# A convolution kernel with its state chain one slot ahead, its input groups one to a slot, and its matrices last in the fourth slot

**Trace summary.** One profiled execution on the slowest core, in us unless ns is written; L12 is line 12 of the kernel. 1 busy time (PEld: TensorE's weight loads), 2 busy tenths in 40 slices (PEclk: granted clock), 3 DMA queues, 4 the chain that ended last, 5 costly groups with the idle time before them and its releaser, 6 DMA issues.

```text
span 1786.3 us, 48909 instructions
## 1 busy us (share of the span) xinstructions
PE 1642.6 (92%) x12804; PEld 1573.5 (88%) x12804; DVE 1274.6 (71%) x3351; ACT 1365.2 (76%) x3605; POOL 1388.5 (78%) x2947
## 2 busy tenths in 40 slices
PE   3999999999999999999999999999999999999998
PEld 2889898888898898988988988988989889889888
DVE  6677776777776777767777767777677777677775
ACT  3777777778777777777777777777777777777776
POOL 4787787787788777878877887778788778878775
PEclk9999999999999999999999999999999999999999
DMA  2355555565455444545544554445455445545554
GB/s 88 117 183 167 179 175 176 179 174 176 167 185 181 170 173 177 184 162 185 177 174 161 189 186 161 182 171 182 161 186 184 165 167 185 183 161 185 171 180 155
DMA packets 81186, 306.60 MB, mean 172 GB/s; under 512 B 10897, under 2 KB 48402, under 8 KB 48530
## 3 DMA queue, kind: packets, MB, share of 16 engines
q1 hardware_dynamic: 81170, 306.42, 50.6%
HBM read 167.90 MB, written 138.48 MB: 172 GB/s over the span
## 4 chain that ended last, share of the span: by engine, by line
PE 24%; issue 21%; DVE 20%; POOL 15%; ACT 14%; DVEq 2%; DMA 2%; POOLq 1%; ACTq 1%; SPq 0%
PE ps_y L846 14%; POOL state_f L435 5%; ACT state_rotated L555 5%; DVE state_scaled L795 4%; PE ps_split L872 4%; DVE readout L723 4%; POOL state L440 4%; PE ps_old L846 2%; DVE u1lo L715 2%; ACT toeplitz_proj_k L516 2%; POOL readout_f L295 2%; POOL prod L291 2%; PE ps_new L846 2%; DVE u2lo L715 2%; DVE red L610 2%
## 5 line engine op out<-in xcount | busy, mean ns | idle before, releaser
L555 ACT ACTIVATE state_rotated<-state_f,lam 64x128 f32<-64x128 f32 x1536 | 614.6, 400 | 39.2
L435 POOL TENSOR_TENSOR state_f<-state_scaled,state_rotated 128x128 f32<-128x128 f32 x768 | 350.4, 471 | 242.8 <-DVE state_scaled L795 211.8
L440 POOL TENSOR_TENSOR state<-state_f,state 128x128 fp32r<-128x128 f32 x896 | 428.6, 497 | 104.4 <-ACT state L564 104.4
L846 PE MATMUL ps_y<-readout,state 128*128 128x256 f32 x2688 | 422.2, 288 | 1.7 <-POOL state L440 1.6
L564 ACT ACTIVATE state<-state_f 128x128 fp32r<-128x128 f32 x896 | 248.0, 306 | 202.4 <-POOL state_f L435 191.2
L846 PEld LDWEIGHTS ps_y<-readout,state 128*128 128x128 f32 x2688 | 371.1, 190 | 12.4 <-POOL state L440 2.2
L808 DVE COPY_PREDICATED x<-mask,ps_y 128x512 f32<-128x512 uint8 x508 | 373.6, 735 | 9.8 <-issue 3.5
L872 PE MATMUL ps_split<-ident,x 128*128 128x128 f32 x2048 | 312.6, 281 | 19.2 <-DVE toeplitz_proj_k L715 12.5
L872 PEld LDWEIGHTS ps_split<-ident,x 128*128 128x128 f32 x2048 | 218.6, 142 | 36.2 <-DVE toeplitz_proj_k L715 29.7
L846 PE MATMUL ps_y<-toeplitz_proj_k,u0hi 128*128 128x256 f32 (+1 forms) x1024 | 183.8, 272 | 0.8 <-DMA toeplitz_proj_k<-k_pad 0.8
L846 PE MATMUL ps_y<-toeplitz_proj_k,u3hi 128*128 128x256 f32 (+1 forms) x1024 | 183.4, 271 | 0.0
(11 more groups left out here) (172 smaller groups left out, 3696.9 us busy)
## 6 DMA issues: line engine op xcount, KB each, us to landing
x<-in_x SPq DMA_DIRECT2D x128, 1024.0 KB, 5.4
out<-x SPq DMA_DIRECT2D x127, 1024.0 KB, 4.4
toeplitz_proj_k<-k_pad SPq DMA_DIRECT2D x256, 128.0 KB, 4.1
k_pad<-toeplitz_proj_k SPq DMA_DIRECT2D x128, 32.0 KB, 2.0
out<-x SPq DMA_DIRECT2D x1, 640.0 KB, 4.6
out<-x SPq DMA_DIRECT2D x3, 128.0 KB, 2.2
c_in<-in_L_cond_C SPq DMA_DIRECT2D x1, 64.0 KB
k_pad<-zero SPq DMA_DIRECT2D x1, 64.0 KB, 11.4
```

Of the source, the lines that this page charges most:

```text
L435: eng.tensor_tensor(SF[:, p, :], Tr[:, p, :], Zr[:, p, :], ALU.add).then_inc(s_next, 1)
L440: eng.tensor_tensor(S[:, p, 1, :], SF[:, p, :], S[:, p, 0, :].bitcast(F32), ALU.subtract).then_inc(s_split, 1)
L555: eng.activation(Zr[half, p, :], SF[other, src, :], ACT.Copy, scale=lam[other, r, 1:2]).then_inc(rotated, 1)
L846: ins = eng.matmul(dst, lhs[i == 2], rhs[i == 1], start=first and i == 0, stop=i == 2, skip_group_check=True)
```

**Starting point.**

| | us | share of the span |
|---|---|---|
| profiled execution, its own time | 1788.03 | |
| span in its trace | 1786.3 | |
| TensorE matmuls busy | 1642.6 | 92% |
| ScalarE busy | 1365.2 | 76% |
| GpSimd busy | 1388.5 | 78% |
| VectorE busy | 1274.6 | 71% |
| DMA, packets' time over 16 engines | | 50.6% |

**Task.**

```python
B, H, L = 128, 128, 2048; N = 64
dtA = (-exp(log_A_real) + 1j * A_imag) * exp(log_dt)[:, None]          # H x N
Cs = C * (exp(dtA) - 1) / A
K = 2 * einsum('hn,hnl->hl', Cs, exp(dtA[:, :, None] * arange(L))).real # H x L
mask = arange(L) < length[:, None]
u = x * mask[:, None, :]
y = causal_convolution(u, K) + u * D[:, None]                           # by FFT in the reference
out = x + y * mask[:, None, :]
```

**Modification.** The state of a slot is made one slot earlier (`ahead`), and the old and new state of a slot are added, and split, by one instruction each over adjacent places (`made`). The readout of channel k + 3 is multiplied in the first slot and summed in the second of step k; the powers of channel k + 4 are multiplied in the third and summed in the fourth. Each slot has one input group, which TensorE takes at its start; before, the first slot had two and the fourth none. The readout is split in the third slot ahead of the input group, and the matrices group comes after the direct products of the fourth slot, where it came between the old and the new half.

```diff
-        INPUT_GROUPS = ((0, 1), (2,), (3,), ())
+        INPUT_GROUPS = ((0,), (1,), (2,), (3,))
+        def ahead(k, d):
+            if d == 3:
+                return [] if final(k) else [(k + 1, 0)]
+            return [(k, 0), (k, 1)] if first(k) and d == 0 else [(k, d + 1)]
+        def made(k, d):
+            p = [place(d, old) for old in handoffs(k, d)]
+            return slice(p[0], p[-1] + 1)
...
GpSimd, in step:
-                def next_state(d, old):
-                    n, p = rotation_no(k, d, old), place(d, old)
-                    eng.wait_ge(scaled, n + 1)
-                    eng.wait_ge(rotated, n * 2 + 2)
+                def next_states(k, d):
+                    p = slice(0, 1) if d == 0 else made(k, d)
+                    last = rotation_no(k, d, d == 0 or final(k))
+                    eng.wait_ge(scaled, last + 1)
+                    eng.wait_ge(rotated, last * 2 + 2)
                     eng.tensor_tensor(SF[:, p, :], Tr[:, p, :], Zr[:, p, :], ALU.add).then_inc(s_next, 1)
...
                 for d in range(4):
-                    for old in handoffs(k, d):
-                        if old or d > 0:
-                            next_state(d, old)
-                    next(generated, None)
-                    for old in handoffs(k, d):
-                        state_lo(d, old)
-                    if d < 2:
+                    for j, e in ahead(k, d):
+                        if handoffs(j, e) and not (first(j) and e == 0):
+                            next_states(j, e)
...
+                    if exists(k, 3) and d == 0:
+                        generated = readout(k + 3, (u + 3) % UNROLL, quad)
+                        next(generated)
+                    if exists(k, 4) and d == 2:
+                        eng.wait_ge(splits, PROLOGUE_GROUPS.index((True, 1)) + (SPLIT_CREDIT + 1) if first(k)
+                                    else group_no(k - 1, 4) + (SPLIT_CREDIT + 1))
+                        generated = powers(k + 4, u)
+                        next(generated)
+                    for j, e in ahead(k, d):
+                        if handoffs(j, e) and not (first(j) and e == 0):
+                            states_lo(j, e)
+                    if exists(k, 3) and d == 1:
                         next(generated, None)
-                    if d == 1:
-                        next(generated, None)
...
+                    if exists(k, 4) and d == 3:
+                        next(generated, None)
...
ScalarE, in step (VectorE's scale, k_lo_of, q_lo_of and u_lo are moved alike):
                 for d in range(4):
-                    for old in handoffs(k, d):
-                        if old or d > 0:
-                            rotate(d, old)
-                    if exists(k, 2):
-                        for g in INPUT_GROUPS[d]:
-                            split_hi(group_no(k, g), group_no(pk, g) % 2, u_hi(g, (u + 2) % UNROLL))
+                    for j, e in ahead(k, d):
+                        for old in handoffs(j, e):
+                            if old or e > 0:
+                                rotate(j, (u + (d == 3)) % UNROLL, e, old)
+                        if first(j) and e == 0:
+                            states_hi(j, e)
                     if d == 2 and exists(k, 3):
                         if not first(k):
                             eng.wait_ge(y_ready, y_no(k - 1, 3) + 1)
                         q_hi_of(k + 3, (u + 3) % UNROLL)
-                    for old in handoffs(k, d):
-                        state_hi(d, old)
+                    if exists(k, 2):
+                        for g in INPUT_GROUPS[d]:
+                            split_hi(group_no(k, g), group_no(pk, g) % 2, u_hi(g, (u + 2) % UNROLL))
+                    for j, e in ahead(k, d):
+                        if handoffs(j, e) and not (first(j) and e == 0):
+                            states_hi(j, e)
...
TensorE, in step:
                 for d in range(4):
+                    input_groups(d)
                     eng.wait_ge(y_out, y_no(k, d) + 1)
                     if not first(k):
                         direct(d, True)
-                    if d == 0:
-                        input_groups(d)
                     if d == 0 and not final(k):
 
                         eng.wait_ge(splits, (PRO_GROUPS if first(k) else group_no(k - 1, 3) + 1) + SPLIT_CREDIT)
                         eng.wait_ge(t_loaded[(u + 1) % UNROLL], 32 if first(k) else (quad + (u == 3)) * 32 + 32)
-                    if d == 3 and exists(k, 3):
-                        matrices_group(k + 3, (u + 3) % UNROLL, group_no(k, 4), group_no(pk, 4) % 2)
                     if not final(k):
                         ins = direct(d, False)
                         if d == 0 and first(k):
                             ins.then_inc(y_ready, 1)
+                    if d == 3 and exists(k, 3):
+                        matrices_group(k + 3, (u + 3) % UNROLL, group_no(k, 4), group_no(pk, 4) % 2)
...
-                    if d > 0:
-                        input_groups(d)
```

More of the change, by code:

```diff
@@ L292, in outer @@
                                   hi_b[i], lo_b[i], ALU.mult).then_inc(step_done, 1)
-            yield
+            yield 0
             eng.wait_ge(step_done, steps + 2)
             eng.tensor_tensor(dst, products[0][:, 0:n * AR], products[1][:, 0:n * AR], ALU.add).then_inc(step_done, 1)
-            yield
+            yield 1
         def backward(r):
@@ L403, in _, with powers, readout @@
             gen_step = sem("gen_step")
-            def matrices(h, r, quad):
-                for _ in outer(eng, prod, gen_step, h * 6 - 6, backward(r), X, r, AA - 1):
-                    yield
+            def powers(h, r):
+                yield from outer(eng, prod, gen_step, h * 6 - 6, backward(r), X, r, AA - 1)
+            def readout(h, r, quad):
                 eng.wait_ge(gen_step, h * 6 - 3)
                 eng.wait_ge(tables_ready, quad * 2 + 2)
-                for _ in outer(eng, prod, gen_step, h * 6 - 3, Qf[:, r % 2, :], XG, r, AA):
-                    yield
+                for part in outer(eng, prod, gen_step, h * 6 - 3, Qf[:, r % 2, :], XG, r, AA):
+                    if part == 0:
+                        yield
                 eng.wait_ge(gen_step, h * 6)
@@ L426, in _, with states_lo @@
             eng.wait_ge(powers_ready, 4)
-            for _ in matrices(1, 1, 0):
-                pass
+            for part in (powers(1, 1), readout(1, 1, 0)):
+                for _ in part:
+                    pass
             def step(k, u, q):
-                def next_state(d, old):
-                    n, p = rotation_no(k, d, old), place(d, old)
-                    eng.wait_ge(scaled, n + 1)
-                    eng.wait_ge(rotated, n * 2 + 2)
+                def next_states(k, d):
[3 more added lines that the diff above has]
+                    eng.wait_ge(rotated, last * 2 + 2)
                     eng.tensor_tensor(SF[:, p, :], Tr[:, p, :], Zr[:, p, :], ALU.add).then_inc(s_next, 1)
-                def state_lo(d, old):
-                    p = place(d, old)
-                    eng.wait_ge(s_hi, state_no(k, d, old) + 1)
+                def states_lo(k, d):
+                    p = made(k, d)
+                    eng.wait_ge(s_hi, y_no(k, d) + 1)
                     eng.tensor_tensor(S[:, p, 1, :], SF[:, p, :], S[:, p, 0, :].bitcast(F32), ALU.subtract).then_inc(s_split, 1)
@@ L443, in step @@
                     arguments(1)
[L444 to L452, removed]
@@ L453, in step @@
-                for d in range(4):
-                    for old in handoffs(k, d):
-                        if old or d > 0:
-                            next_state(d, old)
-                    next(generated, None)
-                    for old in handoffs(k, d):
-                        state_lo(d, old)
-                    if d < 2:
+                quad = 0 if first(k) else QUADS - 1 if q is None else q if u == 0 else q + 1
+                if first(k):
+                    eng.wait_ge(splits, PROLOGUE_GROUPS.index((True, 0)) + (SPLIT_CREDIT + 1))
+                    for _ in powers(2, 2):
+                        pass
@@ new lines, in step @@
+                for d in range(4):
+                    for j, e in ahead(k, d):
[13 more added lines that the diff above has]
+                        if handoffs(j, e) and not (first(j) and e == 0):
+                            states_lo(j, e)
+                    if exists(k, 3) and d == 1:
@@ L461, in step @@
                         next(generated, None)
-                    if d == 1:
-                        next(generated, None)
+                    if d == 1 and u == 0 and q is not None:
+                        tables(q + 1)
                     if d == 1 and u == 2 and q is not None:
                         arguments(q + 2)
-                if u == 0 and q is not None:
-                    tables(q + 1)
+                    if exists(k, 4) and d == 3:
```

(42 more changed lines are left out.)

**Outcome.** New time over old: 1.0293, so slower.

The kernel became slower: 1838.07 us, median of four runs (1837.19 to 1839.18), against 1785.1 us; ratio 1.0293, 95% interval 1.0275 to 1.0311. That is 53 us more, where 98 us less were forecast. The profiled execution has a span of 1835.6 us.

A forecast was written before the change was run, and what follows sets the result against it. The prediction took TensorE to bound the kernel: 1785 us less 106 us of its waits (93.5 readout, 12.5 input group) gives 1679, plus 8 us for late loads of x gives 1687 us, range 1670 to 1715.

The forecast's parts named there:

- TensorE as the bound: Whole kernel: TensorE, busy 1642.6 of 1786.3 us, was claimed to set the time.
- its one large wait, 103.2 us for the readout: Fourth slot, matrices group waiting for the split readout: 103.2 us in 108 waits, 93.5 us of it to go.
- a smaller one: Input group held until the matrices group has left its buffer: 12.5 us, to go with one input group per slot.
- the unloading of GpSimd and ScalarE: Merged state instructions and earlier state chain unload both engines; by itself claimed to cost or save nothing on TensorE's path.
- the term given back, 8 us: Buffers of x: loads landing late in the shorter step, about 12.8 us, were expected to add 8 us.
- the strongest way to a slower kernel: Every load of x as late as the latest, 8.1 us: loop 14.7 us a step, about 1920 us; slower had chance 0.05.

**Why the prediction was wrong.**

**What bounds the kernel.** The prediction took TensorE as the bound, because it was busy 92% of the span, and its one large wait, 103.2 us for the readout, as a cost that an earlier readout would remove; it took that wait and a smaller one, 93.5 + 12.5 = 106 us, off the kernel's time in full. This is the step that failed. With a third of the direct products left out of the kernel before, 16 matmuls a step at 0.11 to 0.12 us from start to start or an estimated 230 us, it took 1789.6 us beside 1787.2 us: TensorE was busy 155.5 us less and waited 138.1 us longer for the same readout, 241.3 us in all, and its share of the chain of waits that ended last fell from 24% to 3%. The step of 13.6 us was already set by the other engines, and the wait was TensorE's slack. The profile of the kernel before carried the warning: TensorE held 24% of the chain that ended last, GpSimd, VectorE and ScalarE 49% together.

The Trainium skill (Perfetto Trace Analysis, Identifying the Most-Contended Engine) says that the busy share of matmuls is no good measure of how close a kernel is to its roofline, and names the share of peak FLOPs and the busy share of weight loads in its place. No run here measures the distance to a roofline. What this case shows is that neither busy share told what set the time: matmuls were busy 92% of the span before and weight loads 88%, and leaving out a sixth of the matmuls, 2048 of 12804, gained nothing.

**The wait itself.** That the readout would no longer be late was right: of 103.2 us 12.5 were left, all in the opening. The 12.5 us of an input group's wait for the matrices' buffer went as well. In their place TensorE waited 128 us at the group that opens a step, for the split of the group before. That wait was not forecast, and it is a symptom too: with the opening group put behind other products the kernel took 1825.5 us, the waits at input groups almost vanished, 71.2 us of waits for an output's copy and 19.8 us at the matrices group came up, and the four steps kept their usual lengths within 0.2 us. The other way round, with the readout's split put back behind the states, TensorE waited 118.0 us for the readout again, more than the 103.2 that were to be saved, and the kernel was 33.5 us faster than the changed one.

**The main cause.** The step of the changed kernel is set by a ring of waits over GpSimd, ScalarE and VectorE, without TensorE: states added, rotated, scaled and split, the readout summed and split, and the next step's first states behind it in VectorE's queue. The changed order put two things on that ring. The readout's split stands ahead of the next step's first scaling, and VectorE waited 193.7 us in 127 waits for ScalarE's part of it, where it was 28.2 us in 64 before. And since the powers are made half a step sooner, the tables that they need stand between the readout's sum and the third slot's state, 3.3 us in one step of four. With both moved behind the states that they held up, and everything else of the change kept, the kernel took 1768.6 us: 69.4 us less than the changed kernel's 1838.1 and 16 less than before. The readout's split alone gave 33.5 us, the tables alone 13.4. With the tables alone moved, the step that holds them went from 14.64 to 12.51 us and the next from 12.95 to 15.18, with TensorE at 2% of the chain that ended last: the time of the tables only moved from one step to the next. With the readout's split out of the ring, moving the tables gave 1804.5 - 1768.6 = 35.9 us. The usual lengths of four steps in a row sum to 54.5 us before, 55.5 in the changed kernel and 53.7 with both moved.

**The counterproof.** The prediction held that the unloading of GpSimd and ScalarE would cost or save nothing, as they were off the path. They were on the path, and the order of their queues counted more than their load: both were less busy after (1304.5 and 1327.4 us for 1388.5 and 1365.2), and the kernel was slower. With VectorE and ScalarE made to split the fourth slot's input group ahead of the next states, which serves TensorE first, it took 1916.0 us.

**The loads of x.** They were the term given back, 8 us, and the strongest way to a slower kernel. They cost 4.0 us in five waits, and the latest landed after 6.9 us instead of 8.1. The side on which the time ended was named with the wrong mechanism.

**TensorE's own part.** In the changed kernel leaving out the third pass gave 17.4 us; its granted clock fell from 0.988 to 0.961 with it, so that this is no clean measure of what hangs on TensorE. The stretches of half clock can be priced from the steps themselves: in eleven places of the changed kernel the clock fell, and the two steps around each fall were together 1.1 to 1.2 us longer than their usual lengths, an estimated 12.7 us in all. With the tables moved the clock did not fall there, the mean was 0.999 for 0.988, and the kernel was 13.4 us faster, while the usual lengths of the four steps summed to the same, 55.6 and 55.5 us. So the 53 us are, by estimate, some 33 us of longer usual steps (about 1.05 us in each of 32 groups of four) and some 13 us of half clock; the rest is not accounted for. Not tried alone: the merged state instructions, the state chain one slot ahead without the readout's place, and the decay scalars, most of which VectorE now makes a slot earlier. How much the rest of the change would bring by itself is open.

**What to carry to other kernels.**

Before a wait of the busiest engine is counted as gain, follow what releases it: if the chain runs round through the other engines and back to itself in one step, the wait may be slack. Leaving out part of the engine's work in a trial run tells: here a sixth of TensorE's matmuls went, and the time stayed. In a queue, try what waits for another engine behind the operations of the recurrence: that took this kernel from 1838.1 to 1768.6 us, and splitting an input group for TensorE ahead of them took it to 1916.0. A step of three engines at 70 to 72% each can still be full.

**What the runs showed of the hardware.**

TensorE's granted clock fell in eleven places of the changed kernel's steady part, each time 0.8 to 1.5 us after the end of a wait of 1.9 us at the group that opens a step. One of them (stretches of the changed kernel: us, busy times, clock in the third column from the end):

```profile
238.00:240.00 2.00, 0.47 (x5) 0.47 (x5) 0.98 (x3) 1.75 (x5) 1.47 (x4) 1.00 0.00 0
240.00:242.00 2.00, 2.00 (x14) 2.00 (x13) 1.71 (x5) 1.90 (x5) 0.98 (x3) 0.64 0.05 9
242.00:244.00 2.00, 2.00 (x8) 2.00 (x8) 1.21 (x3) 1.46 (x5) 2.00 (x4) 0.51 0.96 389
244.00:246.00 2.00, 2.00 (x19) 2.00 (x19) 1.10 (x3) 1.65 (x4) 1.26 (x2) 1.00 0.51 160
```

TensorE had been busy 0.47 of 2 us, and its clock then stood at 0.64 and 0.51 in the next two rows, at the lower level of 1.2 GHz for most of that time, before it was back at 1.00. The fall takes an estimated 0.36 x 2 + 0.49 x 2 = 1.7 us from TensorE, of which 1.1 to 1.2 us showed in the length of the steps. A wait of 1.91 us stood also at 1023.58 us, and there the clock stayed at 1.00; of the 31 waits for that buffer 19 went without a fall. What decides between them, no run here shows. In the kernel before, whose steady waits reached about 1.4 us, the mean clock was 0.999. With the third pass of the direct products left out it was 0.961 in the changed kernel, and that kernel was 17.4 us faster nevertheless.
